# Blanking the whole dispatch buffer early, in place of sixteen pads at the experts' counts

**Trace summary.** The page is one execution under the profiler, slowest core; times in us unless marked ns, Lnnn a source line. Parts: engine busy times, 40 slices in busy tenths (PEclk is TensorE's granted clock), DMA queues, the critical chain, the costliest instruction groups (busy, mean ns, idle before and its releaser), DMA issues.

```text
span 749.0 us, 12303 instructions
## 1 busy us (share of the span) xinstructions
PE 558.6 (75%) x2886; PEld 395.6 (53%) x2902; DVE 408.5 (55%) x843; ACT 272.6 (36%) x501; POOL 227.6 (30%) x335
## 2 busy tenths in 40 slices
PE   3778898988658968687865624499998697679940
PEld 2555555655326646445643413277776575567730
DVE  4464776677434887857698383344343443343316
ACT  3244345334232454523244100335453453344313
POOL 0022333123220333320256344124443233233412
PEclk9776999999875798979998766589999898989985
DMA  6020010000003300240111238646875566546566
GB/s 232 9 58 17 17 29 16 16 17 16 17 0 114 112 15 15 99 154 1 56 61 78 102 139 306 231 113 133 200 187 116 178 126 191 170 84 101 107 141 248
DMA packets 32084, 75.28 MB, mean 101 GB/s; under 512 B 5428, under 2 KB 7094, under 8 KB 30390
## 3 DMA queue, kind: packets, MB, share of 16 engines
q0 software_dynamic: 9760, 37.75, 20.0%
q1 hardware_dynamic: 22294, 37.17, 15.1%
HBM read 44.22 MB, written 30.43 MB: 100 GB/s over the span
## 4 chain that ended last, share of the span: by engine, by line
PE 51%; DVE 13%; DMA 9%; issue 9%; ACT 5%; POOL 5%; SPq 4%; POOLq 2%; ACTq 1%; DVEq 0%
PE pair L459 8%; PE pair L461 6%; PE pair L460 6%; DMA w_raw<-in_experts 5%; PE qkv_ps L459 2%; PE pair L849 2%; PE pair L535 2%; PE pair L497 2%; SPq L418 2%; PE out_a L459 2%; DMA qT<-maxT 2%; PE qkv_ps L460 2%; PE qkv_ps L461 2%; ACT probs L1452 2%; PE out_a L460 1%
## 5 line engine op out<-in xcount | busy, mean ns | idle before, releaser
L1800 POOL DMA_INDIRECT sums<-y_sb,slot_rows x38 | 60.1, 1583 | 105.2 <-ACT y_sb L1648 97.6
L459 PE MATMUL pair<-w_lo,xsT_hi 128*128 (+1 forms) x160 | 73.1, 457 | 11.3 <-DVE w_lo L1291 9.2
L460 PE MATMUL pair<-w_hi,xsT_lo 128*128 (+1 forms) x160 | 68.6, 429 | 0.0
L461 PE MATMUL pair<-w_hi,xsT_hi 128*128 (+1 forms) x160 | 68.4, 427 | 0.0
L1291 DVE TENSOR_TENSOR w_lo<-w_raw,w_hi (+1 forms) x72 | 45.5, 687 | 38.3 <-ACT w_hi L1583 37.5
L1695 POOL TENSOR_SCALAR_AFFINE_SELECT probs<-probs 128x1024 f32<-128x1024 f32 x32 | 36.0, 1126 | 96.7 <-ACT probs L1452 96.7
L1721 POOL TENSOR_TENSOR xprob<-xprob,xrec 128x512 f32<-128x512 f32 x32 | 33.3, 1048 | 91.2 <-DVE xrec L1094 91.2
L959 DVE TENSOR_REDUCE neg_max<-pair 128x8 f32<-128x1024 f32 x32 | 39.1, 1223 | 30.9 <-PE pair L513 30.9
L1362 DVE TENSOR_TENSOR z<-silu_g,pair 128x256 f32<-128x256 f32 x39 | 16.4, 420 | 66.4 <-ACT silu_g L1635 66.4
L1583 ACT CAST w_hi<-w_raw (+1 forms) x72 | 40.0, 621 | 33.5 <-DMA w_raw<-in_experts 31.2
L459 PEld LDWEIGHTS pair<-w_lo,xsT_hi 128*128 128x128 f32 x160 | 33.2, 207 | 25.6 <-issue 19.1
(11 more groups left out here) (317 smaller groups left out, 1353.8 us busy)
## 6 DMA issues: line engine op xcount, KB each, us to landing
w_raw<-in_experts POOLq DMA_DIRECT2D x11, 1536.0 KB, 6.9
xs_in<-dispatched SPq DMA_DIRECT2D x41, 272.0 KB, 3.3
dispatched<-blank SPq DMA_DIRECT2D x17, 272.0 KB, 3.0
x<-sums SPq DMA_DIRECT2D x16, 256.0 KB, 5.8
sums<-blank SPq DMA_DIRECT2D x10, 256.0 KB, 3.2
xT<-in_xT SPq DMA_DIRECT2D x8, 256.0 KB, 2.8
x_in<-in_x SPq DMA_DIRECT2D x8, 256.0 KB, 2.7
ctxT<-in_ctxT SPq DMA_DIRECT2D x8, 256.0 KB, 2.7
```

The costliest lines, as they stand in the source:

```text
L459: pe.matmul(out, stat_hi, mov_lo, start=start, stop=False)
L460: pe.matmul(out, stat_lo, mov_hi, start=False, stop=False)
L461: return pe.matmul(out, stat_hi, mov_hi, start=False, stop=stop)
L1800: pool.indirect_dma_start(acc_dram[q], bass.IndirectOffsetOnAxis(ap=slot_rows[q][:, 0:1], axis=0), y_sb[q][:], None, compute_op=ALU.add).t ...
```

**Timings so far.**

| what | value |
|---|---|
| time, median of 3 runs | 752.25 us (752.18 to 752.72) |
| the profiled execution: its own time, its span | 750.58 us, 749.0 us |
| busy share of TensorE, VectorE, ScalarE, GpSimd | 75%, 55%, 36%, 30% |
| mean rate of the DMA engines over the span | 101 GB/s |
| chain of waits, share of the span: PE, DVE, DMA, SPq | 51%, 13%, 9%, 4% |
| SPq L418 on that chain | 2% |
| dispatched<-blank: transfers, size, median from issue to landing | 17, 272.0 KB, 3.0 us |
| sums<-blank: the same | 10, 256.0 KB, 3.2 us |

**Reference program.**

```python
scores = jax.nn.sigmoid(x @ gate_w.T) + bias
topk_w, topk_idx = jax.lax.top_k(scores, TOPK)
topk_w = topk_w / (jnp.sum(topk_w, axis=-1, keepdims=True) + 1e-20)
cw = jnp.sum(jax.nn.one_hot(topk_idx, E, dtype=x.dtype) * topk_w[..., None], axis=1)
g = jnp.einsum('th,eih->eti', x, Wg)
u = jnp.einsum('th,eih->eti', x, Wu)
z = jax.nn.silu(g) * u
zw = z * cw.T[:, :, None]
out = jnp.einsum('eti,ehi->th', zw, Wd)
out = out + jax.nn.silu(x @ Sg.T) * (x @ Su.T) @ Sd.T
...
x = _layernorm(x + _L0_attn_ref(x, L0_attn_w_qkv, L0_attn_w_o), axis=-1)
x = _layernorm(x + _L0_xattn_ref(x, ctx_4096, ctx_4096, ...), axis=-1)
x = _layernorm(x + _L0_ffn_ref(x, L0_ffn_gate_w, L0_ffn_bias, ...), axis=-1)
```

**Patch.** All 145 blocks of 128 rows of `dispatched` are written from `blank`: twelve in each of the eight steps of SyncE's loop over self-attention, right after that step's transfer of the maxima and load of x, and 49 between the context loads of cross-attention. The sixteen pads, the registers that held their rows, and the two VectorE operations that worked these out are gone. GpSimd's first scatter waits for all 145. `blank` is filled at the start of the kernel, with `row_ids` loaded there too, and its tile no longer lies among those that share their memory with self-attention's.

```diff
+BLANKS = IDLE_ROW // SLOT + 1
+PER_SELF = 12
...
             sp.dma_start(causal[:], T["causal"]).then_inc(consts_in, 16)
+            sp.dma_start(row_ids[:], T["row_ids"]).then_inc(consts_in, 16)
...
+            def blank_rows(first, n):
+
+                for k in range(first, first + n):
+                    sp.dma_start(xs_dram[SLOT * k:SLOT * (k + 1), :], blank[:]).then_inc(blanked, 16)
...
             max_to_rows(0)
+            sp.wait_ge(blank_ready, 1)
...
                 if 0 < b < B - 1:
                     sp.wait_ge(y1_ready, b)
                     load_x(b + 1, (b + 1) % 2)
+                blank_rows(PER_SELF * b, PER_SELF)
...
-            with sp.Fori(1, B // 2) as i:
+            left = PER_SELF * B
+            for i in range(1, B // 2):
                 load_ctx(i * 2, 0)
                 load_ctx(i * 2 + 1, 1)
-
-            sp.wait_ge(blank_ready, 1)
-            sp.dma_start(xs_dram[IDLE_ROW:IDLE_ROW + SLOT, :], blank[:]).then_inc(padded, 16)
+                if i < 3:
+                    half = (BLANKS - PER_SELF * B + 1) // 2
+                    blank_rows(left, min(half, BLANKS - left))
+                    left += half
+
...
-            sp.wait_ge(pads_ready, 1)
-            with sp.Fori(0, NE // 4) as i:
-                rows = [sp.value_load(pad_row[0:1, bass.ds(i * 4 + j, 1)], min_val=0, max_val=IDLE_ROW - SLOT) for j in range(4)]
-                for row in rows:
-                    sp.dma_start(xs_dram[bass.ds(row, SLOT), :], blank[:]).then_inc(padded, 16)
             sp.wait_ge(tables_ready, 1)
-            sp.wait_ge(padded, 16 * (NE + 1))
             sp.wait_ge(scattered, 16 * TOPK * B)
...
+            dve.memset(blank[:], 0.0).then_inc(route, 1)
             dve.memset(neg_half[:], -0.5).then_inc(consts_ready, 1)
-            dve.wait_ge(consts_in, 48)
+            dve.wait_ge(consts_in, 64)
+            dve.wait_ge(route, 1)
+            dve.tensor_copy(blank[:, ID:ID + 1], row_ids[:, B:B + 1]).then_inc(blank_ready, 1)
...
-                link(dve.tensor_tensor(pad_f[:], count[0:1], region[0:1], ALU.add))
-                dve.tensor_copy(pad_row[:], pad_f[:]).then_inc(pads_ready, 1)
...
                 if b == HB + 1:
                     pool.wait_ge(rows_ready, 1)
+                    pool.wait_ge(blanked, 16 * BLANKS)
```

More of the change, by code:

```diff
@@ L122, in program @@
         row_of = sb("row_of", [128, TOPK, B], I32); row_ids = sb("row_ids", [128, B + 1])
+        blank = sb("blank", [128, XW])
         x2T_hi = sb("x2T_hi", [128, KC, B // 2, 128], F32R)
@@ L202, in program @@
         work = sb("work", [128, 4]); col = sb("col", [128, COLS])
-        ring = sb("ring", [1, NE + 2 * SETS], I32); tab_f = sb("tab_f", [1, NT + 1]); tab = sb("tab", [1, COLS, NT], I32); pad_f = sb("pad_f", [1, NE]); pad_row = sb("pad_row", [1, NE], I32)
+        ring = sb("ring", [1, NE + 2 * SETS], I32); tab_f = sb("tab_f", [1, NT + 1]); tab = sb("tab", [1, COLS, NT], I32);
         stored_f = sb("stored_f", [1, 2]); stored = sb("stored", [1, 2], I32)
-        blank = sb("blank", [128, XW])
         slot_weight = sb("slot_weight", [128, NT]); slot_id = sb("slot_id", [128, NT])
@@ L282, in program @@
         route = sem("route"); chosen_ready = sem("chosen_ready"); ranks_done = sem("ranks_done"); rows_ready = sem("rows_ready")
-        scattered = sem("scattered"); tables_ready = sem("tables_ready"); pads_ready = sem("pads_ready"); columns_ready = sem("columns_ready"); columns_turned = sem("columns_turned"); padded = sem("padded")
+        scattered = sem("scattered"); tables_ready = sem("tables_ready"); columns_ready = sem("columns_ready"); columns_turned = sem("columns_turned"); blanked = sem("blanked")
         blank_ready = sem("blank_ready"); base_stored = sem("base_stored")
@@ L396, in _ @@
             MOE_CONSTS = ((gate_in, "gate"), (bias_e, "bias_e"), (region, "region"), (iota16, "iota16"), (tri, "tri"),
-                          (thresholds, "thresholds"), (upto_mask, "upto_mask"), (slot_no, "slot_no"), (rounds, "rounds"), (row_ids, "row_ids"), (ring, "ring"))
+                          (thresholds, "thresholds"), (upto_mask, "upto_mask"), (slot_no, "slot_no"), (rounds, "rounds"), (ring, "ring"))
             for tile, name in MOE_CONSTS:
                 sp.dma_start(tile[:], T[name]).then_inc(moe_in, 16)
-            with sp.Fori(1, B // 2) as i:
+            left = PER_SELF * B
+            for i in range(1, B // 2):
                 load_ctx(i * 2, 0)
                 load_ctx(i * 2 + 1, 1)
-            sp.wait_ge(blank_ready, 1)
-            sp.dma_start(xs_dram[IDLE_ROW:IDLE_ROW + SLOT, :], blank[:]).then_inc(padded, 16)
+                if i < 3:
+                    half = (BLANKS - PER_SELF * B + 1) // 2
+                    blank_rows(left, min(half, BLANKS - left))
+                    left += half
             sp.dma_start(acc_dram[0][TOKENS:TOKENS + SLOT, :], blank[:, 0:D]).then_inc(base_stored, 16)
@@ L1155, in _ @@
             xmax_sub(0, 1)
-            routed = [0]
+            routed = [1]
             def link(ins):
@@ L1308, in _ @@
             dve.memset(ones_bf[:], 1.0).then_inc(tri_ready, 1)
-            dve.memset(blank[:], 0.0).then_inc(route, 1)
             dve.memset(x2[:, :, ID:XW], 0.0).then_inc(route, 1)
-            routed[0] += 2
-            dve.wait_ge(moe_in, 16 * 11)
+            routed[0] += 1
+            dve.wait_ge(moe_in, 16 * 10)
             dve.wait_ge(route, routed[0])
-            dve.tensor_copy(blank[:, ID:ID + 1], row_ids[:, B:B + 1]).then_inc(blank_ready, 1)
             link(dve.tensor_copy(x2[:, :, ID:ID + 1], row_ids[:, 0:B].rearrange("t (b o) -> t b o", o=1)))
@@ L1594, in shared_high @@
                 act.copy(shT_hi[:, f], sh_z[:]).then_inc(shT_hi_ready, 1)
-            act.wait_ge(moe_in, 16 * 11)
+            act.wait_ge(moe_in, 16 * 10)
             act.copy(gate_hi[:], gate_in[:]).then_inc(gate_hi_ready, 1)
```

**After the run.** Run time went down by 1.1%.

The changed kernel took 745.12 us (median of 15 runs, 738.54 to 749.0) against 752.91 us for the kernel before (median of 15 runs beside them, 748.06 to 758.6). The ratio is 0.9887, with a 95% interval from 0.9857 to 0.9918: 0.8 to 1.4% faster. One execution of the changed kernel differs from the next by several microseconds (738.5 us at a mean granted clock of 0.864, 749.0 us at 0.852), so stretches are compared here, and steps at the same clock, rather than single times. The ratios leave out runs more than 1.5% above the fastest of their kernel, which concerns only four of the ten runs with the pads put back. The profiled execution took 745.03 us, and its span is 743.4 us.

What follows compares the result with a forecast made beforehand. Where the pads act, SyncE's queue was taken to bound the kernel; 752.25 us less 7.5 us for the pads gives about 744.7 us, with added blanks nearly free. Forecast 744.6 us, between 741.5 and 749 us, chance of faster 0.84.

Steps and rivals of the forecast that it cites:

- The sum: Pads to first slot's load: last pad lands 470.17 us, last scatter 462.7 us, so 7.5 us shorter; 752.25 us becomes about 744.7.
- the last scatter's landing: End of the scatters: leaves GpSimd at 459.54 us, plus the blanks' median landing of 3.2 us, in at 462.7 us.
- Why the pads were slow: SyncE's queue before the first slot: last pad, issued after sixteen row numbers are read into registers, lands only at 470.17 us.
- The early blanks in self-attention: Twelve blanks per step take 8.5 us to issue, are done after 14 us; next maxima come after 21.6 us, queue empty.
- The way to a slower kernel that the prediction priced: Self-attention: maxima land behind slowly draining blanks, 3 us more in each of seven steps, about 766 us; chance of slower 0.11.
- The early blanks in cross-attention: 25 blanks take some 23 us; context loads come every 14.7 us, wanted about two steps later, so still in time.
- The start: Kernel start: loading row_ids there may cost a few tenths of a microsecond.

**Why the prediction was right, and where its steps were off.**

The main cause of the measured outcome is that the first slot no longer waits for the pads. From the first of the last sixteen scatters to the first slot's load the kernel before takes 31.39 us, and 31.40 us in a second profile; the changed kernel takes 23.09 us. Those 8.3 us are the gain, against 7.8 us between the medians (752.91 and 745.12 us). With the pads put back and nothing else undone, the stretch was 29.9 us again and the time 750.42 us, beside 751.73 us for the kernel before.

- **The sum.** The prediction took the last pad's landing, 470.17 us, less an estimate of the last scatter's, 462.7 us, for 7.5 us and forecast 744.6 us; 745.12 us was measured. The term that was mis-sized is the last scatter's landing: the prediction added 3.2 us, the blanks' median, to the end of GpSimd's instruction of 0.96 us, 4.2 us from its start; in the changed kernel it lands 2.73 us after its start. With that landing the sum is 470.17 - 458.58 - 2.73 = 8.9 us; 0.3 us less came of a last scatter that started 19.28 us behind the first of the sixteen in place of 19.01 us, and 0.3 us less of 1.08 us in place of 0.79 us between the last landing and the first slot's load, which leaves the 8.3 us of the traces. That the forecast came within 0.6 us is partly luck: single runs of the changed kernel spread from 738.54 to 749.0 us, and the 0.8 us by which the stretch gained more than forecast nearly cancel with the 0.7 us by which the median of the kernel before came out higher (752.91 us in place of 752.25 us).
- **Why the pads were slow.** The prediction named the sixteen row numbers read into registers. This is about half of it, and it left out that pads and scatters share the DMA engines. With the pads put back behind the early blanks the stretch was 29.9 us; with the same sixteen transfers at fixed rows, and no reads, 26.7 us. So the reads and the arithmetic around them are 3.2 us of these 6.8 us. The other 3.6 us are the transfers: the DMA engines were then busy for 0.98 of the time up to the last scatter, an issue took 1.27 us, and the last scatter landed after 6.59 us. The 1.5 us by which the kernel before is longer still (31.4 us) go in part with longer reads (768 ns in the median against 627 ns), and what lengthens them is open. The split is that of one trace each; the times, 750.42 us with the reads and 749.24 us without, do not show it.
- **The early blanks in self-attention.** The prediction had twelve blanks drained 14 us after they begin, of 21.6 us; they were drained after 11.2 us at most. The 5.3 us that it allowed for the last landing held there, where none took more than 4.7 us. Steps at a granted clock of 1.00 took 21.64 us with blanks and 21.58 us without, and the kernel with only seventeen early transfers took 743.76 us, 0.9877 (0.9831 to 0.9922) of the kernel before. The way to a slower kernel that the prediction priced, maxima that land behind blanks, is real but lay beyond this load: with 36 blanks a step the step took 27.7 us, and the kernel 769.59 us.
- **The early blanks in cross-attention.** The prediction held that context loads behind them would still be in time. The waits of the changed kernel have none on a context load, though the 5 us allowed for a landing was too small: blanks took up to 10.0 us to land, and context loads up to 9.2 us, against 3.2 us in the kernel before. From the last maxima to the last sixteen scatters the changed kernel takes 238.5 us, and the kernel before 239.5 and 240.8 us in two profiles.
- **The start.** The prediction gave the load of row_ids at the start a few tenths of a microsecond. Five profiles with it there and three without put it between nothing and 0.9 us up to the first matmul, and at 0.1 to 0.5 us up to the first maxima (42.37 us in one of the three, which differs by 1.7 us from another profile of the same kernel).

The Trainium skill's page "DMA: Bandwidth & Descriptors", section "Issuing engines are not separate DMA queues", says that transfers started by SyncE and by GpSimd run on the same 16 DMA engines and interleave there. The traces agree: pads from SyncE's queue made GpSimd's last scatter land after 6.59 us in place of 2.73 us.

**What to carry to other kernels.**

Work whose content is known early, though its place is known late, can be widened until its place no longer matters, and then done in a stage whose DMA engines stand idle; 35.7 MB of needless writes cost nothing here that the runs could show, against 8.3 us at the place where sixteen were exact. Count such traffic by step, not over the kernel: it was free here as long as it had drained before the next transfer that an engine waited for (11 of 21.6 us); with three times as many blanks in six of the steps a step took 27.7 us, and the kernel 24 us more. Before a difference between two profiles is put down to a change, a second profile of the unchanged kernel shows which stretches are fixed (31.39 and 31.40 us) and which move by themselves (7.2 us up to the last sixteen scatters).

**What the runs showed of the hardware.**

- A register read by SyncE took between 0.26 and 0.95 us in the kernel before. In its chain of waits the first four, ahead of the first pad, take 0.28 to 0.55 us; nine from 445.9 to 463.2 us, with pads and scatters in flight, 0.70 to 0.94 us; one at 463.6 us 0.45 us; and the last two, from 464.5 us on, 0.27 and 0.26 us. The DMA share was 1.01 from 460.0 to 463.2 us and 0.00 from 464.4 to 465.4 us, so that slow reads go with busy DMA engines; no run here separates the two further. The Trainium skill's page "DMA: Bandwidth & Descriptors", section "Latency and other measured facts", gives a floor of about 600 ns for a `tensor_load`; the 262 ns measured for SyncE's TENSOR_LOAD lie below it, and the measurement decides.
- A transfer's issue is not a fixed cost. In the kernel before, the first two pads of each group of four took 0.33 to 0.36 us, and the other two up to 1.12 us. The 145 early blanks took 0.64 us in the median, and sixteen pads at fixed rows, beside sixteen scatters, 1.27 us in the median at a DMA share of 0.98.
- With stores of 272 KB blocks to HBM the DMA engines moved 342 GB/s, all traffic together, while twelve were issued, and 383 GB/s through a step of 36.
